# A gate block, the first maxima and the order of scores moved within the slots of a fused attention, expert and feed-forward kernel

**Profile.** The page is one execution under the profiler, slowest core; times in us unless marked ns, Lnnn a source line. Parts: engine busy times, 40 slices in busy tenths (PEclk is TensorE's granted clock), DMA queues, the critical chain, the costliest instruction groups (busy, mean ns, idle before and its releaser), DMA issues.

```text
span 1847.8 us, 30997 instructions
## 1 busy us (share of the span) xinstructions
PE 1636.4 (89%) x9842; PEld 1265.3 (68%) x9843; DVE 838.4 (45%) x1934; ACT 781.0 (42%) x1581; POOL 521.8 (28%) x833
## 2 busy tenths in 40 slices
PE   5789989988759999999999846899989999999997
PEld 3456656656448888888888723677767777777766
DVE  6768868778730000000000034555555555555533
ACT  1466666666512222222222224554444454544431
POOL 2335544555430000000000044334324334332000
PEclk7999999999969999999999967999999999999999
DMA  5555545545522112122122144233322322332100
GB/s 166 176 139 141 138 113 141 134 126 145 182 99 88 54 68 82 34 88 69 53 82 85 34 114 117 76 78 79 86 71 78 86 78 78 86 85 68 36 10 13
DMA packets 130760, 169.94 MB, mean 92 GB/s; under 512 B 15041, under 2 KB 106961, under 8 KB 129873
## 3 DMA queue, kind: packets, MB, share of 16 engines
q1 hardware_dynamic: 108352, 118.41, 23.9%
q0 software_dynamic: 12496, 40.64, 6.6%
q10 hardware_dynamic: 9792, 9.44, 1.4%
HBM read 108.65 MB, written 55.59 MB: 89 GB/s over the span
## 4 chain that ended last, share of the span: by engine, by line
PE 70%; DVE 9%; issue 7%; DMA 6%; ACT 4%; SPq 2%; POOL 1%; ACTq 0%; DVEq 0%; POOLq 0%
PE ps L1069 14%; PE ps L1094 11%; PE ps L1078 7%; PE ps L1060 6%; PE ps L1174 6%; PE ps L763 6%; PE ps L882 5%; PE ps L868 4%; PE ps L858 3%; DMA Qst<-qk_parts 2%; PE ps L897 2%; PE ps L917 2%; PE ps L1158 2%; DVE mx L1549 1%; DMA qk_parts<-parts 1%
## 5 line engine op out<-in xcount | busy, mean ns | idle before, releaser
L1549 DVE TENSOR_REDUCE mx<-ps 128x2 f32<-128x512 f32 x512 | 349.0, 689 | 187.0 <-PE ps L858 163.2
L1256 ACT ACTIVATE pr<-ps 128x512 f32<-128x512 f32 x512 | 296.3, 599 | 98.9 <-PE ps L868 87.0
L1094 PE MATMUL ps<-xnT,ew 128*128 128x256 f32 x1024 | 250.0, 389 | 34.8 <-DVE hid L1755 20.6
L1069 PE MATMUL ps<-hid,ew 128*128 128x256 f32 x1152 | 255.3, 380 | 1.4 <-ACT hid L1331 1.2
L1736 DVE TENSOR_TENSOR ey<-ps,eb 128x512 f32<-128x512 f32 x36 | 24.9, 692 | 498.9 <-PE ps L1078 498.9
L858 PE MATMUL ps<-Kst,Qst 96*128 96x256 bf16 x1024 | 201.5, 280 | 46.1 <-DMA Qst<-qk_parts 24.7
L1094 PEld LDWEIGHTS ps<-xnT,ew 128*128 128x128 f32 x1024 | 186.7, 192 | 77.0 <-DVE hid L1755 30.1
L1069 PEld LDWEIGHTS ps<-hid,ew 128*128 128x128 f32 x1152 | 216.4, 190 | 30.5 <-ACT hid L1331 3.0
L868 PE MATMUL ps<-Qst,Kst 120*128 120x256 bf16 x1024 | 199.3, 276 | 29.1 <-ACT pr L1256 27.2
L868 PEld LDWEIGHTS ps<-Qst,Kst 120*128 120x128 bf16 x1024 | 88.1, 99 | 112.9 <-ACT pr L1256 41.2
L858 PEld LDWEIGHTS ps<-Kst,Qst 96*128 96x128 bf16 x1024 | 97.2, 99 | 74.3 <-DVE mx L1549 27.2
(11 more groups left out here) (235 smaller groups left out, 2211.2 us busy)
## 6 DMA issues: line engine op xcount, KB each, us to landing
qk_parts<-parts SPq DMA_DIRECT2D x64, 384.0 KB, 2.7
Kst<-qk_parts SPq DMA_DIRECT2D x64, 192.0 KB
Qst<-qk_parts SPq DMA_DIRECT2D x64, 192.0 KB
ex<-expert_in SPq DMA_DIRECT2D x37, 256.0 KB, 2.7
expert_out<-ey ACTq DMA_DIRECT2D x36, 256.0 KB, 2.1
Kst<-qk_parts SPq DMA_DIRECT2D x64, 128.0 KB
Qst<-qk_parts SPq DMA_DIRECT2D x64, 128.0 KB
ew<-in_W POOLq DMA_DIRECT2D x16, 512.0 KB, 5.9
```

The lines of the kernel that those rows point to most:

```text
L1069: last = mm(bank(2 + m, 0), w2[:, k, m * P:m * P + P], hid[:, 0, k, :], start=k == 0, stop=k == MB - 1)
L1094: last = mm(bank(b, u), Wgu[:, k, lo:lo + P], n2T[:, k, :], start=k == 0, stop=k == KB - 1)
L1256: go(pr[:, h % 8, :, :].rearrange("p a s -> p (a s)"), bank(T_BANK + h % 2), ACT.Exp, scale=SCALE).then_inc(a.exp_done, 1)
L1549: v.reduce_max(mx[:, :, h], two(S_BANK + h % 2), axis=AX).then_inc(a.s_max, 1)
```

**Timings so far.**

| | before |
|---|---|
| median of 3 runs | 1853.58 us (1851.56 to 1854.56) |
| profiled execution, its own time | 1849.3 us |
| span of the profile | 1847.8 us |
| TensorE busy | 1636.4 us, 89% |
| VectorE busy | 838.4 us, 45% |
| ScalarE busy | 781.0 us, 42% |
| GpSimd busy | 521.8 us, 28% |
| 100 to 550 us (first stage): TensorE, VectorE, ScalarE | 377.5, 333.7, 264.4 us of 450 |
| 1550 to 1700 us (last stage): TensorE, VectorE, ScalarE | 143.2, 87.0, 74.7 us of 150 |
| mean granted TensorE clock of the span | 0.963 |

**Task.**

```python
x = x + L0(x, cond)      # attention, 16 heads of width 16, with a coherence factor and a field term
x = x + L1(x, cond)      # rotation (folded into a 256x256 matrix)
x = x + L2(x, cond)      # 8 experts, top 2 of them, 256 -> 512 -> 512 -> 256
x = x + L3(x, cond)      # attention and SwiGLU, below

def attention(x, Wq, Wk, Wv, Wo):
    q, k, v = heads(x @ Wq.T), heads(x @ Wk.T), heads(x @ Wv.T)      # H = 16, dh = 16
    p = softmax(einsum('blhd,bmhd->bhlm', q, k) / sqrt(dh), axis=-1)
    return einsum('bhlm,bmhd->blhd', p, v).reshape(B, L, D) @ Wo.T

def swiglu(x, gate_w, hid_w, out_w):                                 # 256 -> 1024 -> 256
    return silu(x @ gate_w.T) * (x @ hid_w.T) @ out_w.T

x = x + attention(rmsnorm(x, t, ...), Wq, Wk, Wv, Wo)                # L3
x = x + swiglu(rmsnorm(x, t, ...), gate_w, hid_w, out_w)
```

**Change tried.** Four edits. In both attention stages `scores` is issued ahead of `turned` in every slot. Gate and up block 7 goes from slot 7 to slot 8, on all three engines. The maxima of heads 0 to 7 go from slot 9 to slot 10, on TensorE and ScalarE. The down product's first four blocks (slot 9) wait for four finished gate blocks, and the wait for all eight stands in slot 10.

```diff
@@ phase_a and phase_c, tensor
                 for h in range(H):
+                    if i.has(0):
+                        scores(A, i, h)
                     if i.has(-1):
                         turned(A, i.at(-1), h)
-                    if i.has(0):
-                        scores(A, i, h)
...
@@ phase_c, tensor
-                    if h in (2, 4, 6, 7) and i.has(-3):
-                        m = {2: 4, 4: 5, 6: 6, 7: 7}[h]
+                    if h in (2, 4, 6, 8) and i.has(-3):
+                        m = h // 2 + 3
                         pe.wait_ge(act_done, (i.n - 3) * HB + m - int(alone(i)))
                         gate_up(i.at(-3), m, gu_bank(i, m))
...
-                    if h == 9 and i.has(0):
+                    if h == 10 and i.has(0):
                         if i.has(-3):
                             pe.wait_ge(act_done, (i.n - 2) * HB)
                         elif i.has(-1):
...
                         maxima(C, i, 0, LO_BANK)
                     if h in (9, 10, 11, 12) and i.has(-3):
                         if h == 9:
-                            pe.wait_ge(act_done, (i.n - 2) * HB)
+                            pe.wait_ge(act_done, (i.n - 2) * HB - 4)
                             if i.has(-2):
                                 pe.wait_ge(C.pv_read, i.n * 2 - 2)
+                        if h == 10:
+                            pe.wait_ge(act_done, (i.n - 2) * HB)
@@ phase_c, scalar
-                    if h in (0, 2, 4, 6, 7) and i.has(-3):
-                        m = {0: 3, 2: 4, 4: 5, 6: 6, 7: 7}[h]
+                    if h in (0, 2, 4, 6, 8) and i.has(-3):
+                        m = h // 2 + 3
                         gate_half(i.at(-3), m, gu_bank(i, m))
...
-                    if h == 9 and i.has(0):
+                    if h == 10 and i.has(0):
                         maxima_cut(C, i, 0, LO_BANK)
```

More of the change, by code:

```diff
@@ L1205, in phase_c @@
                 for h in range(H):
+                    if i.has(0):
+                        scores(C, i, h)
                     if i.has(-1):
                         turned(C, i.at(-1), h)
-                    if i.has(0):
-                        scores(C, i, h)
                     between(h)
```

**Predicted.** TensorE was taken to bound both stages (busy 143 of 150 us in the last, 378 of 450 in the first), so only waits could change. 1853.6 - 13.5 - 4 = 1836 us, stated as 1838 for returning waits, between 1831 and 1846 us.

**Outcome.** Change in run time: -1.3%.

The changed kernel takes 1829.73 us (median of 4 runs, 1827.66 to 1832.24) against 1852.57 us (1850.63 to 1854.56): 22.8 us less, ratio 0.9873 with a 95% interval of 0.985 to 0.9896. The forecast was 1838 us with a range from 1831 to 1846 us.

A forecast was written before the change was run, and what follows sets the result against it.

The forecast's parts named there:

- a removed wait of TensorE in twelve steps of the last stage: Last stage, steps with a projection: it fills block 7's 0.95 us wait for block 6's bank; 12 x 0.95 = 11.4 us.
- two further steps: Last stage, two steps without a projection: a second pair of attention products ahead of block 7 gains 0.44 us each.
- 1.4 us at the end: Last, lone step of the last stage: the down product no longer waits for gate block 7, about 1.4 us.
- the new order of scores in the first stage: First stage: scores run inside TensorE's waits for exponentials; 0.3 us for each of 14 steps, 4 us, between 0 and 6.
- what might come back elsewhere: Whole run: 1838 us said instead of the sum of 1836, as a removed wait often returns in part elsewhere.
- The way to a slower kernel: Both stages: turned scores 0.22 us later in 16 slots delay exponentials, ScalarE sets the pace; 1861 us; slower by over 0.2%: 0.03.
- a longer wait for VectorE's maxima at the step's end: First stage, step's end: the wait goes to VectorE's maxima (0.76 us), unfilled by turned scores; a later wait for values absorbs that.

**Why the prediction was too small.**

The forecast was a sum: 11.4 us for a removed wait of TensorE in twelve steps of the last stage, 0.9 us for two further steps and 1.4 us at the end, 4 us for the new order of scores in the first stage, less 2 us for what might come back elsewhere. The first three are 13.7 us, rounded there to 13.5.

The changed kernel came out 22.8 us faster and not 15.6 us. The direction and the main cause were right; the sizes of three terms failed, and each misses by about as much. By the medians the moved products of the last stage brought 16.4 us, 2.7 us more than their terms, the new order in the first stage 6.3 us, 2.3 us more than its term, and the 2 us held back were not lost. Each of these medians is uncertain by a few us; the full steps in the timelines repeat within 0.02 us.

- **The main cause of the gain was named rightly: TensorE no longer waits between gate blocks 6 and 7.** With block 7 alone moved a slot later, a full step of the last stage fell from 43.57 to 42.37 us and the run by 13.9 of the 22.8 us (medians).
- **The first term that was too small is the price of that wait.** The forecast took the 0.95 us of idle time that the profile prints. The step lost 1.20 us. Counted from start to start, the kernel before shows why: the pair of products ahead of block 7 started at 1430.21 and block 7 at 1431.54, 1.33 us, where the next operation starts 0.22 us after the pair's start if nothing waits; that is 1.11 us. The first operation after the wait then held TensorE for 1.83 instead of 1.73 us until the next start, another 0.10 us. So 0.16 us of overlap ahead of the gap and 0.10 us behind it are lost and stand in no idle figure. The 0.16 us are the printed 0.38 us less 0.22 us, and the profile's ends of products are modelled, so only the starts are to be counted. The 0.10 us go with a weight load, as the rows below this point show. The new order and the later maxima were the other candidates for the missing 0.26 us: with the order changed in the last stage alone the step stayed at 43.58 us, and with the maxima and down edits added to block 7 it stayed at 42.37 us. The Trainium skill, "TensorE: Matmul & The Clock Gate", section "Step-by-step: what each phase is for", says that the drain of one matmul overlaps the fill of the next, so that only an isolated one shows its drain. The trace agrees: a pair that prints 0.38 us is followed 0.22 us after its start when nothing waits.

The kernel before; the weights of block 7 (PEld) are loaded no earlier than the product starts, at 1431.54:

```profile
1430.21 0.38 PE L858 MATMUL ps<-Kst,Qst 96*128 96x256 bf16 x2
1431.54 1.59 PEld L1094 LDWEIGHTS ps<-xnT,ew 128*128 128x128 f32 x8 [1.23 <-DVE hid L1755]
```

The kernel with block 7 alone moved; the load starts 0.11 us ahead of the product, behind the product before it:

```profile
1432.48 1.59 PEld L1094 LDWEIGHTS ps<-xnT,ew 128*128 128x128 f32 x8
1432.59 1.89 PE L1094 MATMUL ps<-xnT,ew 128*128 128x256 f32 x8
```

- **The count of steps was nearly right.** Eleven of the twelve steps gained 1.1 to 1.3 us. The one with the return of the program's loop gained 0.3 us with block 7 alone and 0.7 us with the whole change, so 0.5 to 0.9 us did come back there: there TensorE also waits for exponentials and for a gate block, and with block 7 alone moved these two waits grew, from 3.11 to 3.61 us and from 0.57 to 0.75 us; what holds them in place was not tested. Of the two steps without a projection the first gained 0.44 us, as forecast, and the second, where only turned scores run in a slot, 0.22 us and not 0.44 us.
- **The end** gained 1.65 us by the timelines of the kernel before and the one with all products moved but the old order, against 1.4 us forecast, for the same reason: a printed wait of 1.38 us. In the profiled execution of the changed kernel most of it is hidden by a spell of 3.4 us in which the granted clock was 0.54 and the output product took 3.48 us instead of 1.97 us.
- **The first stage gained more than the 4 us.** The forecast took TensorE to bound this stage too, and 0.3 us a step from its waits for exponentials. The step fell by 0.44 us, and with the order changed in that stage alone the run fell by 6.3 us. The edits of single slots fit a step that closes as a loop: VectorE holds TensorE back near the end of its chain (0.76 us ahead of L858), ScalarE does so in slots 5 and 6, and in slot 10 VectorE waits for TensorE's scores once more (0.52 us with slot 6 alone reordered, 0.29 us with slots 6 and 10) before its chain up to the values. Scores ahead in slot 6 took 0.15 us off the step, and ahead in slots 6 and 10 all of the 0.44 us. The forecast mentioned that VectorE gets scores earlier, but gave it no price of its own. It also let the time go into a longer wait for VectorE's maxima at the step's end; that wait shrank, from 0.76 to 0.54 us.
- **The 2 us withheld** for waits that return elsewhere were too much: what the timelines show to return is the 0.5 us of the step with the loop's return. The medians of the parts, run separately, add up to the whole (16.4 + 6.3 + 0.1 us), but each part is known only to a few us.
- **The way to a slower kernel** that the forecast named was turned scores that come later and leave ScalarE to set the pace. In the first stage a small piece of that exists: a wait of 0.36 us for ScalarE's copy of the maxima (L1263) now stands in each step ahead of L1013. It lies ahead of the wait for VectorE's maxima that shrank, and the step is 0.44 us shorter all the same. In the last stage no wait of this kind appeared in the full steps.
- **Left open:** with scores first in slots 6 and 10 of the first stage only, eleven steps take 303.6 us, as with all slots, but the run gained 2.4 us (ratio 0.9993, 0.9975 to 1.0011) and not 6.3 us. So what the new order brings a whole run in this stage lies between these two, and only the gain per step is firm.

**What to carry to other kernels.**

On an engine whose operations overlap, price a wait from start to start of the operations around it, against the same pair of operations elsewhere without a wait, and not by the idle time that a profile prints: here the 0.95 us printed were 1.20 us, a quarter more, in each of a dozen steps. Where a step closes as a loop over several engines, go once around it and add what an edit takes off at every place where one engine waits for another; the same reordering was worth 0.44 us a step in the stage with two such places and nothing in the stage where TensorE waited for neither reader. In the last stage, where TensorE is busy 143 of 150 us, moving a product that shares a buffer behind independent work was the cheap repair, and it brought more than the printed wait; in the first stage, removing a printed wait of 0.34 us brought only 0.15 us.

**What the runs showed of the hardware.**

A gap on TensorE ahead of a gate block cost about 0.26 us beyond the idle time shown, 0.16 us ahead of it and 0.10 us behind, at a granted clock of 1.00 in the last stage. It does not grow with the gap: in the same step a printed wait of 0.17 us costs 0.44 us by the count from start to start. A single spell of low clock near the end cost the profiled execution 1.5 us: in the window from 1788.9 to 1792.3 us the granted clock was 0.54, about the lower of the two levels (1.2 of 2.4 GHz), right after TensorE had waited 2.68 us for a transfer. The same product behind a wait of 2.77 us in the kernel before ran at a granted clock of 1.00. The length of the wait does not decide it: behind 2.69 us the product ran at 0.55 with all products moved but the old order, and at 1.00 with scores first in the first stage alone.

```profile
1788.99 3.48 PE L1158 MATMUL ps<-Wo,oT 128*128 128x256 f32 x8 [2.68 <-DMA oT<-oT]
```

```profile
1809.67 1.97 PE L1158 MATMUL ps<-Wo,oT 128*128 128x256 f32 x8 [2.77 <-DMA oT<-oT]
```

```profile
1798.19 3.41 PE L1158 MATMUL ps<-Wo,oT 128*128 128x256 f32 x8 [2.69 <-DMA oT<-oT]
```

```profile
1805.88 1.97 PE L1158 MATMUL ps<-Wo,oT 128*128 128x256 f32 x8 [2.69 <-DMA oT<-oT]
```

The fences are, in this order, the changed kernel, the kernel before, the one with all products moved but the old order, and the one with scores first in the first stage alone. In the profiles of all eight kernels of this case, the two that have the edits of the maxima and the down product ran this product at 0.54 and 0.55 and the six without them at 1.00. With one profile each this can be chance or an effect of the edits, and was not tested; it is a cost of 1.4 to 1.5 us that no sum of waits contains.
